# Routed expert layer of a six-stage macaron block: contiguous stores with an indirect read-back in place of an indirect scatter with a contiguous read-back

## The chip, the cores and the metric

The kernel runs on one core of one Trainium2 chip. The metric is the device time of one execution in microseconds. The core has five engines with queues of their own: TensorE (PE), VectorE (DVE), ScalarE (ACT), GpSimd (POOL) and SyncE (SP), which here only starts transfers. POOL starts the indirect transfers, whose row addresses come from a table in on-chip memory.

## The reference, cut to what matters

2048 tokens (8 x 256) of width 128 pass six stages: a gated expert layer, an attention, the gated expert layer again, a plain expert layer, an RWKV layer, and the plain expert layer again. Each stage adds its result to x. The change touches the two plain expert layers (stages 4 and 6). Such a layer computes, with layer norms ahead of it and behind it:

```python
probs = softmax(flat @ gate_W)                     # 8 experts
topk_w, topk_idx = top_k(probs, 2)                 # two experts for each token
topk_w = topk_w / topk_w.sum(axis=-1, keepdims=True)
out = 0.5 * gelu(flat @ shared_W + shared_b)
for e in range(8):
    h = gelu(flat @ W1[e] + b1[e])                 # 128 -> 512
    out = out + combine[:, e:e + 1] * (h @ W2[e] + b2[e])   # 512 -> 128
out = layernorm(out) * gamma + beta
```

## The kernel before, in words

**Routing.** Each of the 2048 tokens has two (token, expert) pairs, 4096 in all. The pairs are sorted by expert into slots; each expert's run of slots is filled up to a multiple of 128. That gives 39 tiles of 128 slots (`NTILE`), and each tile belongs to one expert. VectorE works out `pos`, the slot of each pair, and from it, with one-hot products on TensorE, the inverse tables: `gidx` (which token row a slot reads) and `sidx` (which pair a slot holds, or a number out of range for a filler slot).

**The tile loop.** All 39 tiles go through the engines in a pipeline:

- POOL gathers the 128 normalised token rows of a tile from device memory into `xg` (`gather`, L374 to L383).
- SP loads the tile's expert weights (514.5 KB) into a ring of seven places (`tile_weights`, L325). From tile 7 on it first waits until the tile seven earlier has left its last product (semaphore `_ysb`).
- PE transposes `xg` (L650), multiplies by the first weight (L661, "up"), ScalarE applies GELU, PE multiplies by the second (L669, "down"), ScalarE adds the bias into `yt`, PE transposes back (L676, four tiles late), and VectorE copies the tile to `yo` (L843). All 39 output tiles have a place of their own in `yo`.
- POOL writes the 128 rows of each output tile to the rows of `y_rows` that belong to their pairs (`scatter`, L385 to L390).

In the two plain layers POOL's program is written as all 39 gathers, then all 39 scatters (L413 to L417). `xg` has 39 places there. In the gated layers (stages 1 and 3), which the change leaves as they are, gathers and scatters alternate and `xg` is a ring of six.

**The tail.** `y_rows` is then in the order of the pairs. When all 39 scatters have landed, SP reads it back with eight contiguous loads of 256 KB (four blocks b of 512 tokens, two picks k; L362 to L367) into `y_in`. For each block VectorE adds both picks, times their weights, onto `sh_tok` (`mixed`, L862 to L871), takes the moments (L297 to L302), POOL computes the inverse deviation with a power (`rstd_pool`, L283 to L286), and VectorE normalises, scales and adds to x (`out_norm`, L882 to L890). VectorE's order is: moments of blocks 0 and 1, norm of 0, moments of 2, norm of 1, moments of 3, norm of 2, norm of 3. The next stage, or the final stores, wait for the blocks of x in turn.

Of the kernel before, what the change touches and what calls it, by code (L numbers as in the profile page):

```python
# [4 lines left out]
F32 = mybir.dt.float32  # L5
R32 = mybir.dt.float32r
U32 = mybir.dt.uint32
# [23 lines left out]
PLACES, PLAG, OUT, HIDS = 7, 7, 4, 12  # L31
# [49 lines left out]
def signals_of_one_use(kind, what):  # L81
    if kind in ("glu", "mlp"):
        per = {"_up": HC * NTILE, "_act": HC * NTILE, "_hid": HC * NTILE, "_dn": HC * NTILE, "_gT": NTILE, "_xt": NTILE,
               "_ysb": NTILE, "_yT": NTILE, "_yo": NTILE, "_xn_out": 16 * NBLK, "_logits": 1, "_scattered": 16 * NTILE, "_incl": 1, "_offs": 1,
               "_te": 1, "_pos": 1, "_onehot": PIECES, "_table": 1, "_idx": 1, "_gap": 1, "_tanh": 1}
        places = WSLOTS if kind == "glu" else PLACES
        for i in range(places):
            per[f"_w_in{i}"] = 16 * turns_of(places, i)
        for i in range(XSLOTS):
            per[f"_xg_in{i}"] = 16 * turns_of(XSLOTS, i)  # L90
        for b in range(NBLK):
            per[f"_y_in0{b}"] = per[f"_y_in1{b}"] = 16
        return per.get(what, NBLK)
    return NBLK
# [27 lines left out]
def build_program(nc, x_in, glu_pack, glu_gate, glu_gate_b, mlp_pack, mlp_gate, mlp_shared, mlp_rows,  # L122
                  attn_pack, rwkv_pack, rwkv_cols, out, stages=("glu", "attn", "glu", "mlp", "rwkv", "mlp")):
    ctx = ExitStack()
    with ctx:
# [76 lines left out]
        pos_i = sb("pos_i", [P, 2 * NT], I32)  # L202
        pos_a = sb("pos_a", [P, 2 * NT], I32)
# [16 lines left out]
        def shared_place(*tensors):  # L220
# [6 lines left out]
            ("xg", [P, NTILE, D], F32), ("xt", [P, 4, TS], F32), ("act_ring", [P, 4, TS], F32),  # L227
# [113 lines left out]

        def moe_sp(sp, n, st, m):
# [18 lines left out]
            if feeds(n):  # L361
                sp.wait_ge(sem("rwkv_w_ready"), 11)  # L362
# [7 lines left out]
        def xg_place(m, j):  # L370

            return j if not m.gated else j % XSLOTS

        def gather(pool, n, st, m, j):  # L374
            slot = j % XSLOTS
            if j >= XSLOTS and not m.gated:
                pool.wait_ge(sem(st + f"_xg_in{slot}"), st.at(f"_xg_in{slot}", 16 * (j // XSLOTS)))
            elif j >= XSLOTS:
                pool.wait_ge(sem(st + "_gT"), st.at("_gT", j - XSLOTS + 1))
            pool.indirect_dma_start(  # L380
                out=xg[:, xg_place(m, j), :], out_offset=None, in_=xn_dram.ap()[:, :],
                in_offset=bass.IndirectOffsetOnAxis(ap=gidx[:, j:j + 1], axis=0)).then_inc(
                sem(st + f"_xg_in{slot}"), 16)  # L383

# [19 lines left out]
        def moe_pool(pool, n, st, m):  # L404
# [6 lines left out]
            if not m.gated:  # L411
                for j in range(NTILE):
                    gather(pool, n, st, m, j)  # L413
                for j in range(NTILE):
                    scatter(pool, n, st, m, j)
                for b in range(NBLK):
                    rstd_pool(pool, st, "_out", b, b % 2)  # L417
                return
            for j in range(XSLOTS):
                gather(pool, n, st, m, j)  # L420
            for j in range(NTILE):
                if j + XSLOTS < NTILE:
                    gather(pool, n, st, m, j + XSLOTS)
                if j >= BEHIND:
                    scatter(pool, n, st, m, j - BEHIND)
            for j in range(NTILE - BEHIND, NTILE):
                scatter(pool, n, st, m, j)
# [212 lines left out]
        def plain_tiles_pe(pe, n, st, m):  # L640
            def tile_in(j):
# [8 lines left out]
                nc.tensor.transpose(turned_in(j), xg[:, j, :], ident[:, :]).then_inc(sem(st + "_gT"), 1)  # L650
# [79 lines left out]
        def moe_dve(v, n, st, m):  # L730
# [84 lines left out]
            nc.vector.tensor_scalar(gidx[:, :], sidx[:, :], NT * P - 1, None, ALU.bitwise_and).then_inc(sem(st + "_idx"), 1)  # L815

# [45 lines left out]
            def mixed(b):  # L862
                for k in range(2):
                    v.wait_ge(sem(st + f"_y_in{k}{b}"), st.at(f"_y_in{k}{b}", 16))
# [974 lines left out]
```

## Time and profile before

| | us |
|---|---|
| median of 3 runs | 1007.37 |
| the three runs | 1001.86, 1007.83, 1007.37 |
| the profiled execution | 1001.86 |
| its span, first to last instruction | 1000.1 |
| busy: PE / DVE / ACT / POOL | 766.3 / 528.4 / 471.1 / 422.0 |

The profile is one execution. "Busy" is the sum of an engine's instructions without overlap; a high share says that the engine works much, not that it sets the end. What sets the end is read stage by stage from the chain of waits and the timeline. An indirect transfer appears twice: POOL is busy about 1 us while it writes the addresses out, and the data lands later. The idle time in square brackets behind a timeline row is that of the engine just before the row, with what ended it; "issue" means nothing that the profile shows.

### The profile page before, as it was taken

Reading aid. Unit: us, or ns where it says so; the run is one execution under the profiler, and the core shown is the slowest. Engines: PE = TensorE matmul, PEld = TensorE weight load, DVE = VectorE, ACT = ScalarE, POOL = GpSimd, SP = SyncE. Lnnn points to the kernel's source line nnn. Section 1 sums busy time; section 2 is a strip of 40 time slices with the busy share of each in tenths; the row PEclk is TensorE's granted clock in tenths of the full one; section 3 lists DMA queues with packets and bytes.
Section 4 is the critical chain, followed back from the end, with each engine's and each line's share of the span. In section 5 each row is a group of like instructions: output and inputs, shape, how many; then the busy total and the mean of one; then the engine's idle time right before and its main releaser. Section 6 shows DMA issues by size and latency. Waiting matters only on the chain.

```text
span 1000.1 us, 17434 instructions
## 1 busy us (share of the span) xinstructions
PE 766.3 (77%) x5348; PEld 679.3 (68%) x5348; DVE 528.4 (53%) x1591; ACT 471.1 (47%) x1323; POOL 422.0 (42%) x442
## 2 busy tenths in 40 slices
PE   5599994577989877399996799993076897899920
PEld 5599994467777665399995669993033566699910
DVE  5556555687576552655554571211979934711118
ACT  3166663335443443066663317772047644177710
POOL 2266652023222221166762117776183401277751
PEclk9599998788989999599998558997577998599965
DMA  5689994262505001479994246992100001479922
GB/s 156 185 270 317 316 306 133 65 154 57 137 1 137 1 1 43 164 234 313 320 296 159 101 153 208 289 318 73 58 0 1 1 1 43 158 236 278 315 80 73
DMA packets 60651, 153.78 MB, mean 154 GB/s; under 512 B 11082, under 2 KB 29459, under 8 KB 60560
## 3 DMA queue, kind: packets, MB, share of 16 engines
q1 hardware_dynamic: 50576, 134.03, 41.8%
q0 software_dynamic: 9984, 18.65, 6.9%
q8 instruction: 44, 0.72, 0.3%
q14 instruction: 47, 0.39, 0.1%
HBM read 134.21 MB, written 20.25 MB: 154 GB/s over the span
## 4 chain that ended last, share of the span: by engine, by line
PE 62%; DVE 22%; issue 4%; POOL 4%; DMA 4%; ACT 3%; SPq 0%; POOLq 0%; ACTq 0%; DVEq 0%
PE bank L661 7%; PE bank L605 7%; PE bank L607 7%; PE bank L669 7%; PE bank L615 7%; PE bank L1137 3%; PE bank L1127 2%; DVE stats L297 2%; DVE sh_tok L867 2%; POOL y_rows L387 2%; PE bank L583 2%; PE bank L540 2%; PE bank L1100 2%; PE bank L1462 2%; DMA y_in<-y_rows 2%
## 5 line engine op out<-in xcount | busy, mean ns | idle before, releaser
L380 POOL DMA_INDIRECT xg<-xn_rows,gidx x156 | 150.4, 964 | 182.7 <-DVE gidx L815 84.2
L387 POOL DMA_INDIRECT y_rows<-yo,sidx x156 | 155.4, 996 | 71.2 <-issue 40.4
L837 DVE SCALAR_TENSOR_TENSOR hid<-bank,weights,act_ring 128x128 f32<-128x128 f32 x312 | 109.5, 351 | 111.5 <-ACT act_ring L470 111.2
L470 ACT ACTIVATE act_ring<-bank,weights 128x128 f32<-128x128 f32 x312 | 114.7, 368 | 74.3 <-DVE hid L837 41.8
L661 PE MATMUL bank<-xt,weights 128*128 128x128 f32 x624 | 123.5, 284 | 2.7 <-ACT xt L497 2.7
L605 PE MATMUL bank<-xt,weights 128*128 128x128 f32 x624 | 123.1, 279 | 1.0 <-ACT xt L463 0.7
L607 PE MATMUL bank<-xt,weights 128*128 128x128 f32 x624 | 122.5, 279 | 0.0
L615 PE MATMUL bank<-hid,weights 128*128 128x128 f32 x624 | 120.6, 275 | 0.0
L843 DVE COPY yo<-bank 128x128 f32<-128x128 f32 x156 | 44.7, 286 | 143.5 <-PE bank L676 137.7
L669 PE MATMUL bank<-hid,weights 128*128 128x128 f32 x624 | 119.7, 277 | 0.0
L661 PEld LDWEIGHTS bank<-xt,weights 128*128 128x128 f32 x624 | 98.0, 200 | 3.2 <-ACT xt L497 3.2
L605 PEld LDWEIGHTS bank<-xt,weights 128*128 128x128 f32 x624 | 96.3, 195 | 1.9 <-ACT xt L463 1.3
L607 PEld LDWEIGHTS bank<-xt,weights 128*128 128x128 f32 x624 | 96.6, 196 | 0.0
L615 PEld LDWEIGHTS bank<-hid,weights 128*128 128x128 f32 x624 | 94.9, 192 | 0.4 <-DVE hid L837 0.4
L669 PEld LDWEIGHTS bank<-hid,weights 128*128 128x128 f32 x624 | 95.0, 194 | 0.0
L960 POOL TENSOR_TENSOR probs<-probs,rowinv 116x512 f32<-116x512 f32 x36 | 40.4, 1122 | 120.4 <-DVE rowinv L1233 120.4
L504 ACT ACTIVATE hid<-bank,weights 128x128 f32<-128x128 f32 x312 | 89.3, 381 | 0.6
L285 POOL TENSOR_TENSOR rstd<-var_eps,neghalf 128x4 f32<-128x4 f32 x16 | 17.5, 1092 | 117.7 <-DVE var_eps L302 117.7
L1467 PE MATMUL bank<-ident,xn_tok 128*128 128x128 f32 x32 | 6.0, 318 | 55.0 <-DVE xn_tok L1592 45.1
L511 ACT ACTIVATE yt<-bank,weights 128x128 f32<-128x128 f32 x78 | 28.7, 368 | 37.9 <-PE bank L669 37.9
L1467 PEld LDWEIGHTS bank<-ident,xn_tok 128*128 128x128 f32 x32 | 4.2, 160 | 59.4 <-issue 46.8
L553 PE MATMUL bank<-ident 128*128 128x128 f32 x128 | 24.2, 349 | 25.6 <-DVE x_tok L867 15.9
(234 smaller groups left out, 1592.6 us busy)
## 6 DMA issues: line engine op xcount, KB each, us to landing
weights<-glu_pack SPq DMA_DIRECT2D x78, 772.5 KB
weights<-mlp_pack SPq DMA_DIRECT2D x78, 514.5 KB, 5.6
v_sb<-v_rows SPq DMA_DIRECT2D x48, 180.0 KB, 6.2
y_in<-y_rows SPq DMA_DIRECT2D x32, 256.0 KB, 5.3
xn_rows<-xm_tok SPq DMA_DIRECT2D x16, 256.0 KB, 2.4
v_rows<-vd SPq DMA_DIRECT2D x16, 256.0 KB, 3.0
xg<-xn_rows,gidx POOLq DMA_INDIRECT x156
y_rows<-yo,sidx POOLq DMA_INDIRECT x156
```

The lines of the kernel that those rows point to most:

```text
L380: pool.indirect_dma_start(out=xg[:, xg_place(m, j), :], out_offset=None, in_=xn_dram.ap()[:, :], in_offset=bass.IndirectOffsetOnAxis(ap=gi ...
L387: pool.indirect_dma_start(out=y_dram.ap()[0:2 * NT * P, :], out_offset=bass.IndirectOffsetOnAxis(ap=sidx[:, j:j + 1], axis=0), in_=yo[:, j ...
L470: act.activation(act_ring[:, k % 4, :], banks[k % 4][:, 0:TS], m.func, bias=weight(m, j, m.bias_act + c, 1)).then_inc(sem(st + "_act"), 1)
L504: act.activation(hid[:, k % HIDS, :], banks[j % 3][:, c * TS:(c + 1) * TS], m.func, bias=weight(m, j, m.bias_act + c, 1)).then_inc(sem(st ...
L605: nc.tensor.matmul(banks[k % 4][:, TS:2 * TS], weight(m, j, c * P, P), xt[:, j % 2, :], start=True, stop=True)
L607: nc.tensor.matmul(banks[k % 4][:, 0:TS], weight(m, j, 512 + c * P, P), xt[:, j % 2, :], start=True, stop=True).then_inc(sem(st + "_up"), 1)
L615: nc.tensor.matmul(YD[j % 2], weight(m, j, 1024 + c * P, P), hid[:, k % 4, :], start=c == 0, stop=c == HC - 1).then_inc(sem(st + "_dn"), 1)
L661: nc.tensor.matmul(banks[j % 3][:, c * TS:(c + 1) * TS], weight(m, j, c * P, P), xt[:, j % 4, :], start=True, stop=True).then_inc(sem(st + ...
L669: nc.tensor.matmul(YD[j % 2], weight(m, j, 512 + c * P, P), hid[:, k % HIDS, :], start=c == 0, stop=c == HC - 1).then_inc(sem(st + "_dn"), 1)
L837: nc.vector.scalar_tensor_tensor(hid[:, k % 4, :], banks[k % 4][:, TS:2 * TS], weight(m, j, m.bias_lin + c, 1), act_ring[:, k % 4, :], ALU ...
L843: nc.vector.tensor_copy(yo[:, j, :], YO if m.gated else turned_out(j)).then_inc(sem(st + "_yo"), 1)
L960: pool.tensor_tensor(pr, pr, rowinv[0:ROWS, u % 4, :].unsqueeze(2).broadcast_to([ROWS, 8, KEYS]), ALU.mult).then_inc(sem(st + "_probs"), 1)
```

## The change

In the two plain layers only:

1. The output tiles are no longer scattered by POOL. SP stores each tile `yo[j]` contiguously, in slot order, to rows 128j to 128j+127 of `y_rows` (`store`). The stores stand in SP's program between the weight loads, eight tiles behind (`PBEHIND`), and the last eight after the last weight load.
2. The read-back is indirect: VectorE leaves the slot numbers as `pos_u`, and POOL fetches, for each pick and each group of 128 tokens, the 128 rows from their slots (`fetch`): 32 indirect fetches of 64 KB in place of eight loads of 256 KB. POOL waits for all stores before the first fetch. The power of a block stands behind the fetches of the next block.
3. The gathers use the ring of six places in `xg`, as in the gated layers: gather j+6 waits for the transpose of tile j. `xg` shrinks from 39 places to 6.

```diff
+        def store(sp, n, st, m, j):
+            sp.wait_ge(sem(st + "_yo"), st.at("_yo", j + 1))
+            sp.dma_start(y_dram.ap()[TS * j:TS * (j + 1), :], yo[:, j, :]).then_inc(sem(st + "_scattered"), 16)
...
+            if not m.gated:
+                for j in range(NTILE):
+                    tile_weights(sp, n, st, m, j)
+                    if j >= PBEHIND:
+                        store(sp, n, st, m, j - PBEHIND)
+                for j in range(NTILE - PBEHIND, NTILE):
+                    store(sp, n, st, m, j)
+                return
...
-            if j >= XSLOTS and not m.gated:
-                pool.wait_ge(sem(st + f"_xg_in{slot}"), st.at(f"_xg_in{slot}", 16 * (j // XSLOTS)))
-            elif j >= XSLOTS:
+            if j >= XSLOTS:
                 pool.wait_ge(sem(st + "_gT"), st.at("_gT", j - XSLOTS + 1))
...
+        def fetch(pool, n, st, m, b, k, t):
+            u = NT * k + t
+            pool.indirect_dma_start(
+                out=y_in[:, k, t, :], out_offset=None, in_=y_dram.ap()[:, :],
+                in_offset=bass.IndirectOffsetOnAxis(ap=pos_u[:, u:u + 1], axis=0)).then_inc(
+                sem(st + f"_y_in{k}{b}"), 16)
...
-            if not m.gated:
-                for j in range(NTILE):
-                    gather(pool, n, st, m, j)
-                for j in range(NTILE):
-                    scatter(pool, n, st, m, j)
-                for b in range(NBLK):
-                    rstd_pool(pool, st, "_out", b, b % 2)
-                return
...
+            pool.wait_ge(sem(st + "_scattered"), st.at("_scattered", 16 * NTILE))
+            pool.wait_ge(sem(st + "_pos"), st.at("_pos", 1))
+            if feeds(n):
+                pool.wait_ge(sem("rwkv_w_ready"), 11)
+            for b in range(NBLK):
+                for k in range(2):
+                    for t in range(TPB * b, TPB * (b + 1)):
+                        fetch(pool, n, st, m, b, k, t)
+                if b:
+                    rstd_pool(pool, st, "_out", b - 1, (b - 1) % 2)
+            rstd_pool(pool, st, "_out", NBLK - 1, (NBLK - 1) % 2)
```

VectorE's wait in `mixed` counts four fetches for each pick and block instead of one load, and one copy (`pos_u`, 32 columns) is added behind `gidx` (behind L815 before).

POOL's program in stage 4 before, from the powers of the entry norm to those of the exit norm. L380 are the gathers, L387 the scatters.

```order
L407 TENSOR_TENSOR scale_in<-var_eps,neghalf 128x4 x4
L380 DMA xg<-xn_rows,gidx 128x128 x39
L387 DMA y_rows<-yo,sidx 4096x128 x39
L285 TENSOR_TENSOR rstd<-var_eps,neghalf 128x4 x4
L1306 TENSOR_TENSOR rstd<-var,neghalf 128x8
```

The same place after the change. L386 are the gathers, L394 the fetches.

```order
L421 TENSOR_TENSOR scale_in<-var_eps,neghalf 128x4 x4
L386 DMA xg<-xn_rows,gidx 128x128 x39
L394 DMA y_in<-y_rows,pos_u 128x128 x16
L286 TENSOR_TENSOR rstd<-var_eps,neghalf 128x4
L394 DMA y_in<-y_rows,pos_u 128x128 x8
L286 TENSOR_TENSOR rstd<-var_eps,neghalf 128x4
L394 DMA y_in<-y_rows,pos_u 128x128 x8
L286 TENSOR_TENSOR rstd<-var_eps,neghalf 128x4 x2
L1327 TENSOR_TENSOR rstd<-var,neghalf 128x8
```

The 39 scatters have left POOL, and 32 fetches stand between the last gather and the powers, two of which now stand between fetches.

SP's program at the end of stage 4's weight loads before: the last load, the read-back, and the first rows of stage 6.

```order
L331 ISA
L331 DMA weights<-mlp_pack 128x1029
L366 DMA y_in<-y_rows 128x512 x8
L345 DMA xn_rows<-xm_tok 128x512 x4
L330 TENSOR_LOAD te_i
```

The same place after the change: the last two weight loads, each with a store behind it.

```order
L332 DMA weights<-mlp_pack 128x1029
L346 DMA y_rows<-yo 128x128
L331 TENSOR_LOAD te_i
L331 ISA x2
L332 ISA
L332 DMA weights<-mlp_pack 128x1029
L346 DMA y_rows<-yo 128x128 x9
L351 DMA xn_rows<-xm_tok 128x512 x4
```

The eight loads of the read-back have left SP's queue; from tile 8 on each weight load has a store of the tile eight earlier behind it, and eight stores end the stage.

## Rows read from the trace of the kernel before

**Rows 1.** The page: its span, and the chain that ended last by line.
```profile
span 1000.1 us, 17434 instructions
...
PE bank L661 7%; PE bank L605 7%; PE bank L607 7%; PE bank L669 7%; PE bank L615 7%; PE bank L1137 3%; PE bank L1127 2%; DVE stats L297 2%; DVE sh_tok L867 2%; POOL y_rows L387 2%; PE bank L583 2%; PE bank L540 2%; PE bank L1100 2%; PE bank L1462 2%; DMA y_in<-y_rows 2%
```
**Rows 2.** Windows of stage 4: busy by engine (instructions), PE clock, DMA share, GB/s.
```profile
610.00:630.00 20.00, 20.00 (x182) 20.00 (x181) 4.31 (x17) 15.64 (x62) 15.13 (x17) 1.00 0.96 312
630.00:650.00 20.00, 20.00 (x182) 20.00 (x182) 4.40 (x16) 15.67 (x61) 15.12 (x17) 1.00 0.95 276
650.00:660.00 10.00, 8.13 (x71) 7.80 (x70) 1.12 (x4) 5.91 (x24) 7.56 (x9) 1.00 0.97 347
...
685.00:730.00 45.00, 0.80 (x4) 0.71 (x4) 27.65 (x113) 0.00 (x0) 15.87 (x22) 0.53 0.17 54
```
**Rows 3.** Timeline of stage 4's tail: start, length, engine, line, tiles, idle before.
```profile
684.17 0.29 DVE L843 COPY yo<-bank 128x128 f32<-128x128 f32 x1 [0.39 <-PE bank L676]
...
694.36 0.98 POOL L387 DMA_INDIRECT y_rows<-yo,sidx  x1 [0.30 <-issue]
696.48 3.67 SPq L366 DMA_DIRECT2D y_in<-y_rows  x8
...
699.60 2.32 DVE L867 SCALAR_TENSOR_TENSOR sh_tok<-y_in,w_tok,sh_tok 128x128 f32<-128x128 f32 x8 [15.14 <-DMA y_in<-y_rows]
...
715.79 2.31 DVE L867 SCALAR_TENSOR_TENSOR sh_tok<-y_in,w_tok,sh_tok 128x128 f32<-128x128 f32 x8
...
719.70 1.03 POOL L285 TENSOR_TENSOR rstd<-var_eps,neghalf 128x4 f32<-128x4 f32 x1 [5.18 <-DVE var_eps L302]
...
723.88 0.69 DVE L889 TENSOR_TENSOR x_tok<-x_tok,sh_tok 128x512 f32<-128x512 f32 x1
```
**Rows 4.** Timeline of stage 6's tail: the last output tile and the last VectorE instruction.
```profile
955.76 0.29 DVE L843 COPY yo<-bank 128x128 f32<-128x128 f32 x1 [0.39 <-PE bank L676]
...
996.55 0.69 DVE L889 TENSOR_TENSOR x_tok<-x_tok,sh_tok 128x512 f32<-128x512 f32 x1
```
**Rows 5.** Groups of POOL instructions: stage 4 (605:646, 647:696), stage 1 (60:140).
```profile
L380 POOL DMA_INDIRECT xg<-xn_rows,gidx x33 | 31.2, 944 | 10.1 <-issue 10.1
...
L387 POOL DMA_INDIRECT y_rows<-yo,sidx x38 | 37.4, 983 | 11.6 <-issue 10.1 <-DVE yo L843 1.5
...
L380 POOL DMA_INDIRECT xg<-xn_rows,gidx x28 | 27.2, 973 | 16.8 <-PE bank L596 16.8
```
**Rows 6.** Stage 4's first gathers beside VectorE, and all gathers (min/median/max ns).
```profile
595.03 0.18 DVE L815 TENSOR_SCALAR gidx<-sidx 128x40 uint32<-128x40 uint32 x1
...
595.74 0.68 DVE L826 TENSOR_TENSOR x_tok<-x_tok,half_beta 128x512 f32<-128x512 f32 x1
596.29 1.05 POOL L380 DMA_INDIRECT xg<-xn_rows,gidx  x1 [32.99 <-issue]
...
597.65 1.13 POOL L380 DMA_INDIRECT xg<-xn_rows,gidx  x1 [0.30 <-issue]
...
601.65 0.94 POOL L380 DMA_INDIRECT xg<-xn_rows,gidx  x1 [0.30 <-issue]
...
L380 POOL DMA_INDIRECT xg<-xn_rows,gidx x156: 941/947/1413, 42.1 to 916.8; - x156
```
**Rows 7.** The chain of waits at the second gather: from its start to its landing.
```profile
597.65 2.67 DMA xg<-xn_rows,gidx
```
**Rows 8.** Stage 4's loop: output tiles five apart, a late product, weight loads, their landing.
```profile
629.90 0.29 DVE L843 COPY yo<-bank 128x128 f32<-128x128 f32 x1 [1.52 <-PE bank L676]
...
639.93 0.29 DVE L843 COPY yo<-bank 128x128 f32<-128x128 f32 x1 [1.38 <-PE bank L676]
...
655.48 0.46 PE L661 MATMUL bank<-xt,weights 128*128 128x128 f32 x2 [0.98 <-ACT xt L497]
...
583.14 89.54 SPq L331 DMA_DIRECT2D weights<-mlp_pack  x39
...
DMA to landing us min/median/max: 5.0/5.5/9.5
```

More of the change, by code:

```diff
@@ L28 @@
 BEHIND = 3
-PLACES, PLAG, OUT, HIDS = 7, 7, 4, 12
+PLACES, PLAG, PBEHIND, OUT, HIDS = 7, 7, 8, 4, 12
 GLU_COLS = 3 * 512 + 2 * HC + 1
@@ L91, in signals_of_one_use @@
         for b in range(NBLK):
-            per[f"_y_in0{b}"] = per[f"_y_in1{b}"] = 16
+            per[f"_y_in0{b}"] = per[f"_y_in1{b}"] = 16 if kind == "glu" else 16 * TPB
         return per.get(what, NBLK)
@@ L202, in build_program @@
         pos_i = sb("pos_i", [P, 2 * NT], I32)
+        pos_u = sb("pos_u", [P, 2 * NT], U32)
         pos_a = sb("pos_a", [P, 2 * NT], I32)
@@ L360, in moe_sp @@
                 sp.wait_ge(sem("v_zero"), 16 * 2)
-            if feeds(n):
-                sp.wait_ge(sem("rwkv_w_ready"), 11)
             for b in range(NBLK):
@@ L423, in moe_pool @@
                     gather(pool, n, st, m, j + XSLOTS)
-                if j >= BEHIND:
+                if m.gated and j >= BEHIND:
                     scatter(pool, n, st, m, j - BEHIND)
-            for j in range(NTILE - BEHIND, NTILE):
-                scatter(pool, n, st, m, j)
+            if m.gated:
+                for j in range(NTILE - BEHIND, NTILE):
+                    scatter(pool, n, st, m, j)
+                return
+            pool.wait_ge(sem(st + "_scattered"), st.at("_scattered", 16 * NTILE))
[9 more added lines that the diff above has]
+            rstd_pool(pool, st, "_out", NBLK - 1, (NBLK - 1) % 2)
         def moe_act(act, n, st, m):
@@ L649, in tile_in @@
                     pe.wait_ge(sem(st + "_xt"), st.at("_xt", j - 2))
-                nc.tensor.transpose(turned_in(j), xg[:, j, :], ident[:, :]).then_inc(sem(st + "_gT"), 1)
+                nc.tensor.transpose(turned_in(j), xg[:, slot, :], ident[:, :]).then_inc(sem(st + "_gT"), 1)
             def up(j, c):
@@ L815, in moe_dve @@
             nc.vector.tensor_scalar(gidx[:, :], sidx[:, :], NT * P - 1, None, ALU.bitwise_and).then_inc(sem(st + "_idx"), 1)
+            if not m.gated:
+                nc.vector.tensor_copy(pos_u[:, :], pos[:, :, :].rearrange("p k t -> p (k t)")).then_inc(sem(st + "_pos"), 1)
             v.wait_ge(sem(st + "_tanh"), st.at("_tanh", 1))
@@ L863, in mixed @@
                 for k in range(2):
-                    v.wait_ge(sem(st + f"_y_in{k}{b}"), st.at(f"_y_in{k}{b}", 16))
+                    v.wait_ge(sem(st + f"_y_in{k}{b}"), st.at(f"_y_in{k}{b}", 16 if m.gated else 16 * TPB))
                     for t in range(TPB * b, TPB * (b + 1)):
```

6 lines of the change are left out of this document (2 added, 4 removed).

## The prediction

> **What bounds the kernel now.** I read the page first. Its chain of work by line [rows 1] is mostly matrix lines; of the lines that the change touches it has the scatters (POOL y_rows L387, 2% of the span) and the read-back (DMA y_in<-y_rows, 2%). So the plain layers are not one case: there is a loop in which TensorE sets the pace, and a tail in which POOL, the transfers and VectorE do. The windows say it plainly [rows 2]: from 610 to 650 us PE is busy all 40 us at full clock, and from 685 to 730 it is busy 0.80 us of 45.
>
> The timeline gives the tail of stage 4 [rows 3]. VectorE copies the last output tile until 684.46. POOL is then far behind with its scatters: the last one starts at 694.36, 9.9 us later. Its rows have landed by 696.48, when SP starts the read-back, and VectorE begins at 699.60 and ends the layer at 723.88 + 0.69 = 724.57. From the last output tile to the end of the layer that is 724.57 - 684.46 = 40.1 us, of which the last 25.0 us are VectorE without a pause. In stage 6 the same stretch is 997.24 - 956.05 = 41.2 us [rows 4], and the final store ends 2.86 us later with the span at 1000.1 [rows 1].
>
> In the loop one output tile leaves every (639.93 - 629.90) / 5 = 2.01 us [rows 8]. The transfers are nearly full meanwhile (DMA share 0.95 to 0.97, and (20 x 312 + 20 x 276 + 10 x 347) / 50 = 305 GB/s over 610 to 660 [rows 2]), and twice in stage 4 PE starts an up product late, the second time by 0.98 us [rows 8]. The trace names ScalarE's copy, but that was done; what was late are the weights, whose landing takes 5.5 us as a rule and 9.5 at most.
>
> **The change part by part.** I price the tail anew, from the end of the last output copy (684.46) to the end of the last norm.
>
> *Stores.* The 39 scatters leave POOL: its backlog of 9.9 us is gone. What is late next is the store of the last tile. The nearest row is the final store of x, 2.86 us from VectorE's end to the end of the span, for 256 KB; bounds 2.1 us (a scatter's 694.36 to 696.48) and 2.9. I take 2.8.
>
> *First fetch.* POOL starts 0.3 us (its usual gap [rows 3]) to 1.1 us (gidx ready at 595.21, gather at 596.29 [rows 6]) after its release. I take 0.8, since this is POOL's first transfer after a wait, as there.
>
> *The fetches.* This is the large term. A fetch is an indirect read of 128 rows of 512 B, the same shape as a gather. POOL's time for a gather is 0.944 us in a quiet stretch and 0.973 beside a busy VectorE in stage 1 [rows 5], plus a gap of 0.30. The first gathers of stage 4 ran beside a VectorE that never paused: from 596.29 to 601.65 are four of them, 1.34 us each [rows 6]. In the new tail VectorE has 25.0 / 4 = 6.2 us of work for a block that takes POOL over 11, so I take 1.29 us for a fetch, between 1.25 and 1.34. POOL issues one after the other, so the last of 32 starts 31 x 1.29 = 40.0 us after the first. Bounds: 31 x 1.25 = 38.8, and 31 x (1.13 + 0.30) = 44.3 if each is as slow as the gather at 597.65.
>
> *The powers between fetches.* Two of the four stand ahead of the last eight fetches: 1.03 us each [rows 3] and some 0.15 to start, 2.4 us (2.2 at the least). At the most POOL pays on top the 0.8 us that its first gather took beyond the usual gap, each time it turns from one kind to the other: 4.0.
>
> *Landing.* From start to landed a gather took 2.67 us [rows 7]; I take 2.7, with 2.6 and 2.8 as ends.
>
> *VectorE behind the last fetch.* Before, the last block took from 715.79 to 724.57, 8.8 us [rows 3]. Of its eight additions four (the first pick, half of 2.31) are done by then: 7.6 us. The power of block 3 starts at 719.70 and ends 1.3 us ahead of its use, so it stays hidden. The other blocks are hidden too: eight fetches and a power take 11.5 us against VectorE's 6.2.
>
> Sum of the new tail: 2.8 + 0.8 + 40.0 + 2.4 + 2.7 + 7.6 = 56.3 us, against 40.1 in stage 4 and 41.2 in stage 6: +16.2 and +15.1, together +31.3 us. Low bounds: 2.1 + 0.3 + 38.8 + 2.2 + 2.6 + 7.6 = 53.6, or +25.9 for both. High: 2.9 + 1.1 + 44.3 + 4.0 + 2.8 + 7.6 = 62.7, or +44.1.
>
> *The loop.* PE, ACT and DVE do the same. The gathers in a ring wait for the transpose six tiles earlier, so each has 6 x 2.01 = 12 us to land. Before, gather j waited for the landing of gather j-6 and still never stalled (gaps of 0.30 only [rows 5], 7.5 us for six), so landing takes under 7.5 us even in the full stretch: hidden. SP issues a transfer in less than half a microsecond (eight in 3.67 us [rows 3]), so two a tile of 2.01 us find room. Behind a store on SP stands the next weight load. Store j-8 needs the output of tile j-8, which PE turns back at the head of its step j-4; load j+1 needs `_ysb` of tile j-6, whose last down product stands in step j-4 too, but at its third chunk. So the store is ready first and delays nothing; if it did, the load's lead of some 8.8 us (4.4 tiles) would shrink by part of a tile.
>
> The bytes in the full stretch do change. Per tile the stores and the gathers now move 2 x 65.5 KB with 527 KB of weights. Before, gathers ran ahead at 1.25 us and scatters lagged behind the weights: when the last weight load is issued at 672.7 [rows 8], some 20 of the 39 scatters are out, now some 30 stores. Ten times 65.5 KB at 305 GB/s is 2.15 us of transfer time more in the full stretch. The lead hides part of it, and the two late products (some 1.9 us together) may move or go. Bounds -1.9 and +3; I take +0.5 a stage, near the middle, +1 in all. The `pos_u` copy (under 0.2 us on VectorE like its neighbour [rows 6]) stands beside gathers that POOL has just begun: nothing.
>
> Sum: 31.3 + 1 = +32.3 us. On the profiled execution, 1001.86 + 32.3 = 1034.2; on the median of the runs shown, which lies 5.5 above it, 1039.7. I say 1036, nearer to the execution that all rows come from.
>
> **A rule that speaks against the change.** The gathers beside a busy VectorE took up to 1.41 us for the usual 0.95 [rows 6]. The Trainium skill, page "SBUF — State Buffer", section "SBUF: two separate sides", says that a transfer issued by GpSimd has its descriptors written by GpSimd's own cores, and that these are locked out while VectorE holds the port pair both share; its example is a transfer of about 620 ns that takes about 3100 beside such a copy. By that rule the fetches would be slowed each time VectorE mixes and normalises beside them, and the stores, now on SP, would be immune. This trace agrees in kind with far smaller amounts: the gathers that met VectorE's long operations took 1.05 and 1.13 us. An estimate by the page's example alone: were half of the 62 counted fetches to take 3.1 us, that would be 31 x 1.8 = 56 us more, and a time near 1090.
>
> **The rivals.** *The port is the bound.* Where VectorE's operations on `y_in`, `sh_tok` and `x_tok` run beside fetches, each fetch pays like the worst four gathers and more: 1.43 us in place of 1.29 gives 31 x 0.14 = 4.3 us a stage, 1036 + 8.7 = 1045. For it: the maximum of 1.41 us [rows 6]. Against: the gathers in stage 1's loop, where VectorE has four products and a copy to do in every tile, took 0.973 on average [rows 5].
>
> *The loop turns transfer-bound.* Each tile needs 527 + 131 = 658 KB; at 305 GB/s that is 2.16 us for 2.01 of PE. Over the 32 tiles behind the seven preloaded, 4.8 us a stage, less the 0.5 counted: 1036 + 8.6 = 1045. For it: DMA share 0.96 and two late products already. Against: single windows reach 312 and 347 GB/s [rows 2], and the ring gives each load time to spare.
>
> *The other side: the read-back hides.* Could POOL hand out eight fetches and a power in the 6.2 us that VectorE needs for a block, (6.2 - 1.2) / 8 = 0.63 us a fetch, VectorE alone would set the tail: 2.8 + 0.8 + 7 x 0.63 + 2.7 + 25.0 = 35.7 us, which is 4.4 and 5.5 less than before, and the time 1001.86 - 9.9 + 1 = 993. Up to a fetch of (40.1 - 16.3) / 31 = 0.77 us the tail of stage 4 would be no longer than before. For it: the 32 reads depend on nothing but the stores, and only POOL's issue keeps them apart; SP issued its eight loads in 3.67 us. Against: the shortest of 156 gathers took 0.941 us, and then its gap [rows 6].
>
> That the change doesn't do what it says is excluded by the order of the instructions.
>
> **How the numbers follow.** Forecast 0.72, each of the two slower rivals 0.12, the hidden read-back 0.02, and 0.02 for something in between that cancels the loss. The measurement of this kernel can tell about 1% from no change. All but the last two cases lie over 2% above it: slower 0.96, same 0.02, faster 0.02. The range: low, 1001.86 + 25.9 - 2 = 1026; high, the 1045 of either rival and some of the 5.5 us by which the runs differ: 1049. It leaves out both rivals at once, all high bounds at once (1001.86 + 44.1 + 6 = 1052) and the hidden read-back.
>
> **What would show each step.** In the profile after: a group of 64 fetches of 0.95 to 1.0 us with gaps of 0.30; POOL busy nearly without pause for 42 to 43 us from some 3.6 us after the last `yo` copy; VectorE waiting for y_in in each block; a tail of 56 us in both layers; the loop within 1 us of its length; weights landing within the lead. A tail near 40 us would prove the forecast wrong in its main term; fetch durations of 1.1 and more would show the port; late up products spread over the loop would show the transfers.

## The result, and the profile after

The changed kernel takes 1031.62 us (median of five runs, 1030.32 to 1036.45) against 1007.37 us for the kernel before (five runs, 1001.86 to 1008.1). The ratio is 1.0254, with a 95% interval of 1.0213 to 1.0295: slower. The forecast was 1036, with a range of 1026 to 1049. Medians in this document leave out single runs that lie far above the others of the same kernel, such as one of the four of e3, at 1119.82 us.

The page of the changed kernel's first profiled execution: the span, the chain of work by engine, and the group of the fetches (busy us, mean ns of one, idle time before them and what ended it). L394 are the new fetches; the scatters of the plain layers (L387) are gone.

```profile
span 1047.3 us, 17407 instructions
...
PE 60%; DVE 18%; POOL 8%; issue 6%; DMA 3%; ACT 3%; SPq 0%; ACTq 0%; POOLq 0%; DVEq 0%
...
L394 POOL DMA_INDIRECT y_in<-y_rows,pos_u x64 | 62.1, 971 | 64.7 <-DMA y_rows<-yo 46.2
```

The timeline of the same execution around stage 4's tail. L864 is the copy that was L843 before, L888 the additions (before L867), L910 the last step of the norm (before L889).

```profile
699.74 0.29 DVE L864 COPY yo<-bank 128x128 f32<-128x128 f32 x1 [0.39 <-PE bank L695]
...
701.84 0.94 POOL L394 DMA_INDIRECT y_in<-y_rows,pos_u  x1 [21.96 <-DMA y_rows<-yo]
...
743.37 0.95 POOL L394 DMA_INDIRECT y_in<-y_rows,pos_u  x1 [0.30 <-issue]
...
752.83 0.69 DVE L910 TENSOR_TENSOR x_tok<-x_tok,sh_tok 128x512 f32<-128x512 f32 x1
```

From the end of the last output copy to the end of the last norm: 753.52 - 700.03 = 53.5 us, against 40.1 before [rows 3]. POOL starts its last fetch 41.5 us after its first. That stretch is the change's main cost.

The span of 1047.3 us must not be compared with the 1000.1 of before. It is longer than any of the 39 timed runs on record (1023.11 to 1040.66), and part of it comes from code that the change leaves alone. Here is the loop of stage 1, a gated layer, in the windows (busy time and instructions of PE, PEld, DVE, ACT, POOL; granted clock; DMA share; GB/s), first of the changed kernel, then of the kernel before:

```profile
60.00:160.00 100.00, 99.25 (x838) 95.02 (x838) 51.46 (x168) 55.15 (x193) 61.22 (x62) 1.00 0.91 294
```

```profile
60.00:160.00 100.00, 99.73 (x895) 99.57 (x893) 57.74 (x179) 67.67 (x207) 61.49 (x62) 1.00 0.90 294
```

In the same 100 us there are 838 matrix products in place of 895, and the two gated loops took 128.3 and 130.6 us for 120.4 and 120.2 before. Two further profiles of the changed kernel had 119.6 to 120.0 us there. So the sums below go by the second of these, "the changed kernel, third time", with a span of 1033.4 us. Its tails are those of the first profile to within 0.15 us.

### The profile page after: what moved, and what is told of

The parts are those of the page before. It is cut to its first block, busy times and chain, and to the rows that moved or that the text cites. A ratio compares the mean times of both kernels' runs of the same rounds, so it can differ in the third digit from the quotient of the medians.

```text
span 1047.3 us, 17407 instructions
## 1 busy us (share of the span) xinstructions
PE 775.0 (74%) x5348; PEld 678.7 (65%) x5348; DVE 524.0 (50%) x1593; ACT 453.1 (43%) x1323; POOL 407.8 (39%) x428
## 3 DMA queue, kind: packets, MB, share of 16 engines
q1 hardware_dynamic: 59504, 134.95, 40.1%
## 4 chain that ended last, share of the span: by engine, by line
PE 60%; DVE 18%; POOL 8%; issue 6%; DMA 3%; ACT 3%; SPq 0%; ACTq 0%; POOLq 0%; DVEq 0%
PE bank L624 8%; PE bank L680 7%; PE bank L626 7%; PE bank L688 7%; PE bank L634 6%; POOL y_in L394 5%; PE bank L1158 3%; PE bank L1148 2%; PE bank L602 2%; PE bank L1121 2%; PE bank L1483 2%; PE bank L559 1%; PE bank L1484 1%; DVE stats L298 1%; DVE rowmax L1241 1%
## 5 line engine op out<-in xcount | busy, mean ns | idle before, releaser
L386 POOL DMA_INDIRECT xg<-xn_rows,gidx x156 | 150.3, 964 | 231.2 <-DVE gidx L834 84.2
L624 PE MATMUL bank<-xt,weights 128*128 128x128 f32 x624 | 128.3, 288 | 6.2 <-ACT xt L482 3.3
L680 PE MATMUL bank<-xt,weights 128*128 128x128 f32 x624 | 124.5, 286 | 4.3 <-issue 2.5
L626 PE MATMUL bank<-xt,weights 128*128 128x128 f32 x624 | 122.6, 279 | 0.0
L864 DVE COPY yo<-bank 128x128 f32<-128x128 f32 x156 | 44.7, 286 | 152.0 <-PE bank L695 77.0
L680 PEld LDWEIGHTS bank<-xt,weights 128*128 128x128 f32 x624 | 98.9, 202 | 4.9 <-issue 2.6
L401 POOL DMA_INDIRECT y_rows<-yo,sidx x78 | 79.7, 1022 | 55.3 <-issue 28.5
L523 ACT ACTIVATE hid<-bank,weights 128x128 f32<-128x128 f32 x312 | 89.2, 382 | 0.6 <-issue 0.2
L394 POOL DMA_INDIRECT y_in<-y_rows,pos_u x64 | 62.1, 971 | 64.7 <-DMA y_rows<-yo 46.2
L981 POOL TENSOR_TENSOR probs<-probs,rowinv 116x512 f32<-116x512 f32 x36 | 40.4, 1121 | 119.9 <-DVE rowinv L1254 119.9
```

The costliest lines, as they stand in the source:

```text
L386: pool.indirect_dma_start(out=xg[:, slot, :], out_offset=None, in_=xn_dram.ap()[:, :], in_offset=bass.IndirectOffsetOnAxis(ap=gidx[:, j:j ...
L394: pool.indirect_dma_start(out=y_in[:, k, t, :], out_offset=None, in_=y_dram.ap()[:, :], in_offset=bass.IndirectOffsetOnAxis(ap=pos_u[:, u: ...
L401: pool.indirect_dma_start(out=y_dram.ap()[0:2 * NT * P, :], out_offset=bass.IndirectOffsetOnAxis(ap=sidx[:, j:j + 1], axis=0), in_=yo[:, j ...
L523: act.activation(hid[:, k % HIDS, :], banks[j % 3][:, c * TS:(c + 1) * TS], m.func, bias=weight(m, j, m.bias_act + c, 1)).then_inc(sem(st ...
L624: nc.tensor.matmul(banks[k % 4][:, TS:2 * TS], weight(m, j, c * P, P), xt[:, j % 2, :], start=True, stop=True)
L626: nc.tensor.matmul(banks[k % 4][:, 0:TS], weight(m, j, 512 + c * P, P), xt[:, j % 2, :], start=True, stop=True).then_inc(sem(st + "_up"), 1)
```

## The experiments

**What the stretches are.** Each plain layer is split in the timeline at the first gather, the end of the last output copy and the end of the last norm. "Between" runs from the end of stage 4 to the first gather of stage 6: the RWKV layer and stage 6's entry, which no kernel here alters. All in us, one profiled execution each. The seven rows from "changed, first profile" to e7 have the same loop, with the stores on SP (e4 without the ring); beyond that only their tails differ:

| kernel | loop 4 | tail 4 | between | loop 6 | tail 6 | span |
|---|---|---|---|---|---|---|
| before, first profile | 88.2 | 40.1 | 144.1 | 87.4 | 41.2 | 1000.1 |
| before, e5 | 88.7 | 39.6 | 144.1 | 88.1 | 40.4 | 999.0 |
| before, e11 | 89.1 | 39.3 | 144.0 | 87.9 | 40.9 | 999.1 |
| before, e12 | 88.4 | 39.7 | 151.1 | 86.6 | 41.7 | 1006.3 |
| changed, first profile | 90.6 | 53.5 | 142.7 | 93.2 | 53.6 | 1047.3 |
| changed, e1 | 91.3 | 53.5 | 150.9 | 88.2 | 53.6 | 1036.8 |
| changed, e9 | 88.6 | 53.6 | 150.4 | 87.0 | 53.5 | 1033.4 |
| e4 all gathers ahead | 89.4 | 53.5 | 143.0 | 90.3 | 53.6 | 1030.2 |
| e2 half the fetches | 88.6 | 34.7 | 151.8 | 90.7 | 34.9 | 1003.1 |
| e3 eight direct loads | 89.2 | 29.7 | 143.8 | 92.3 | 29.7 | 982.6 |
| e7 32 direct loads | 87.9 | 30.7 | 143.2 | 92.0 | 30.7 | 988.1 |
| e6 stores twice | 91.0 | 53.4 | 151.0 | 91.0 | 53.4 | 1038.5 |
| e10 the same again | 91.2 | 53.6 | 151.5 | 92.8 | 53.5 | 1041.7 |
| e8 before, alternating | 101.0 | 32.5 | 142.9 | 100.5 | 32.4 | 1005.2 |

**e1, the changed kernel again.** No edit.

> The changed kernel once more, unedited, for a second profile: in the first one the gated loops (stages 1 and 3), whose code did not change, took 128.3 and 130.6 us against 120.4 and 120.2 before. Theory (the loss is the 32 fetches in each tail): tails of 53 to 54 us from the last yo copy to the last norm, gated loops back at 120 to 122 us, span 1025 to 1036. Rival (the change slows the transfers everywhere, for instance by where its tiles now lie): gated loops at 128 us or more again, and they carry a good part of the loss.

1038.49 us, one run. Tails of 53.5 and 53.6 us, gated loops of 119.8 and 119.9. The tail repeats; the long gated loops do not. The span of 1036.8 lies just above the range that I had named.

**e2, half the fetches.** Only the first pick is fetched, and its rows serve for both, so the sum over the two experts is replaced by one expert's row twice.

```diff
-                for k in range(2):
-                    for t in range(TPB * b, TPB * (b + 1)):
-                        fetch(pool, n, st, m, b, k, t)
+                for t in range(TPB * b, TPB * (b + 1)):
+                    fetch(pool, n, st, m, b, 0, t)
...
```

> Half the fetches: only the first pick is fetched, and VectorE adds it twice, so the second pick is left out of the result. Theory (POOL hands out one fetch after the other, 1.27 us each): 16 fetches fewer in each tail, but all eight additions of the last block now stand behind its last fetch: 16 x 1.27 - 1.2 = 19.1 us less a stage, 38 us less than the changed kernel, about 993 us. Rival (a fixed wait for stores and landings, not the number of fetches): under 10 us less, above 1021.

998.06 us (ten runs, 994.37 to 1006.46), 0.9904 of before (0.9878 to 0.9929). The tails shrink to 34.7 and 34.9 us, by 18.8 each: 16 fetches at 1.25 to 1.28 are 20.0 to 20.5, less the 1.2 us of the last block's first four additions, which now stand behind the last landing too. The time is 5 us above the 993 that I had expected, and that is not in the tails; in this profile stage 6's loop took 90.7 us. The tail follows the number of indirect transfers that POOL issues.

**e3, the same bytes read by SP.** The fetches are taken out, and SP reads the rows in eight contiguous loads behind the same stores, as before. The permutation back into the order of pairs is left out.

```diff
+                sp.wait_ge(sem(st + "_scattered"), st.at("_scattered", 16 * NTILE))
...
+                for b in range(NBLK):
+                    src = y_dram.ap()[0:2 * NT * P, :].rearrange("(k p t) d -> p k t d", k=2, p=P)[:, :, TPB * b:TPB * (b + 1), :]
+                    for k in range(2):
+                        sp.dma_start(y_in[:, k, TPB * b:TPB * (b + 1), :], src[:, k, :, :]).then_inc(
+                            sem(st + f"_y_in{k}{b}"), 16)
                 return
...
-                for k in range(2):
-                    for t in range(TPB * b, TPB * (b + 1)):
-                        fetch(pool, n, st, m, b, k, t)
```

> Stores by SP as in the changed kernel, but the read-back is again eight contiguous loads by SP, so the rows are not put back in the order of the tokens. Theory (fetches cost what they take on POOL, and the scatter backlog of 9.9 us was the only gain to be had): tail = 1.8 for the store, 3.1 for the first load, 25 us of VectorE = 30 us against 53.7, 24 us less a stage, about 984 us; 20 us below the kernel before. Rival (the stores on SP's queue cost in the loop as much as the backlog gave): about 1000 to 1007, as before.

984.34 us (three runs, 980.96 to 987.61), 0.977 of before (0.9716 to 0.9823). The timeline of its tail in stage 4 (L865, L889 and L911 are the copy, the additions and the last step):

```profile
683.94 0.29 DVE L865 COPY yo<-bank 128x128 f32<-128x128 f32 x1 [0.38 <-PE bank L696]
685.79 3.64 SPq L374 DMA_DIRECT2D y_in<-y_rows  x8
688.96 2.31 DVE L889 SCALAR_TENSOR_TENSOR sh_tok<-y_in,w_tok,sh_tok 128x128 f32<-128x128 f32 x8 [4.73 <-DMA y_in<-y_rows]
...
713.24 0.69 DVE L911 TENSOR_TENSOR x_tok<-x_tok,sh_tok 128x512 f32<-128x512 f32 x1
```

A tail of 713.93 - 684.23 = 29.7 us, 25.0 of it VectorE without a pause (688.96 to 713.93), as in [rows 3]. So the contiguous stores alone would have taken away the backlog of 9.9 us and more; what turned that into a loss of 13.5 us is the indirect read. The rows also part two terms that I had lumped: SP is let go 1.56 us after the last copy's end, which is the store's landing, where POOL's first fetch stands at 1.80.

**e7, 32 direct loads of 64 KB.** As e3, but with the fetches' number and size, so that only the kind of transfer differs. The permutation is left out here too.

```diff
+                        for t in range(TPB):
+                            sp.dma_start(y_in[:, k, TPB * b + t, :], src[:, k, t, :]).then_inc(
+                                sem(st + f"_y_in{k}{b}"), 16)
...
```

> The contiguous read-back by SP again, but cut into 32 loads of 64 KB, as many and as large as the fetches, still without putting rows in the order of the tokens. Theory (the price is POOL's issue of an indirect fetch, 1.25 us each, not the number of transfers): SP issues one in under 0.45 us, eight in 3.4, so the first block is there some 2 us later than with eight large loads and VectorE sets the rest: 2 us a stage more than with eight, about 990 us. Rival (32 small transfers are slow whoever issues them): near the changed kernel, above 1015.

987.06 us (984.0 to 990.18), 0.98 of before (0.975 to 0.985). Tails of 30.7 us: 32 transfers in place of eight cost 1.0 us more, not the 2 that I had put.

```profile
688.34 0.29 DVE L866 COPY yo<-bank 128x128 f32<-128x128 f32 x1 [0.39 <-PE bank L697]
690.20 15.03 SPq L375 DMA_DIRECT2D y_in<-y_rows  x32
693.52 1.14 DVE L890 SCALAR_TENSOR_TENSOR sh_tok<-y_in,w_tok,sh_tok 128x128 f32<-128x128 f32 x4 [4.89 <-DMA y_in<-y_rows]
```

SP issues the 32 in 15.03 us, 0.47 each, against POOL's 1.28. That is below the 0.77 us at which, by the prediction's third rival, the tail would be no longer than before. Number and size of the transfers are not the cause. What is left is the engine that issues them and their indirect kind; no run parts these two, as none has POOL issue direct loads.

**e4, no ring for the gathers.** The changed kernel with 39 places in `xg`, each gather waiting for the landing of the gather six before, as before the change.

```diff
-            ("xg", [P, XSLOTS, D], F32), ("xt", [P, 4, TS], F32), ("act_ring", [P, 4, TS], F32),
+            ("xg", [P, NTILE, D], F32), ("xt", [P, 4, TS], F32), ("act_ring", [P, 4, TS], F32),
...
-            if j >= XSLOTS:
+            if j >= XSLOTS and not m.gated:
+                pool.wait_ge(sem(st + f"_xg_in{slot}"), st.at(f"_xg_in{slot}", 16 * (j // XSLOTS)))
+            elif j >= XSLOTS:
...
```

> The changed kernel with part 3 undone: xg has 39 places again and POOL gathers all tiles up front. Theory (the ring costs nothing, as each gather has 12 us to land): as the changed kernel, 1029 to 1034. Rival (the ring's gathers arrive late at the start or under load and lengthen the loop): 3 to 8 us faster than the changed kernel.

1031.74 us (1024.57 to 1033.77), 1.0223 of before (1.0169 to 1.0278): the changed kernel's own time. Tails 53.5 and 53.6. The ring neither costs nor gives anything that can be measured.

**e6 and e10, more bytes in the loop.** The transfer rival, pushed: 31 of the 39 output tiles are stored a second time, 2.0 MB more in each loop, 6.5 us of transfer at the 314 GB/s that the changed kernel's windows show. e10 is e6 once more.

```diff
+            if j < 31:
+                sp.dma_start(y_copy.ap()[TS * j:TS * (j + 1), :], yo[:, j, :]).then_inc(sem(st + "_copied"), 16)
```

> The changed kernel with the stores of tiles 0 to 30 issued twice, the second time into another buffer in device memory that nobody reads: 31 x 65.5 KB = 2.0 MB more in each plain loop. Theory (the loop runs with nearly full transfers, so bytes added there make weights late): 2.0 MB at 305 to 320 GB/s is 6.5 us a stage, of which the loads' lead hides a little; 8 to 13 us more in all than the changed kernel, about 1041 us, the loops 94 to 96 us. Rival (the lead hides it, the late products have another cause): loops of 88 to 92 us as in the changed kernel, and the time within 3 us of it.

> The kernel with doubled stores once more, for a second profile: its time lay 11 us above the changed kernel, as the bytes would make it, but its profiled loops took 91.0 us each against 88 to 91 without the second stores, and the RWKV stage, which is not touched, 151 us against 143. Theory (the lead hides the added bytes, the rest is the RWKV stage's TensorE clock): loops under 92.5 us again. Rival (the added bytes lengthen the loops): 94 us or more in at least one of them.

e6: 1042.51 us (1040.39 to 1046.17), 1.0373 of before (1.0324 to 1.0422), 7.9 us more than the changed kernel's 1034.66 in e9 (another chip; in e9 the ratio to before is 1.0267); e10: 1043.64, one run. The loops are 91.0, 91.0, 91.2 and 92.8 us, mean 91.5, where e1 and e9 have 91.3, 88.2, 88.6 and 87.0, mean 88.8. But the seven profiles of the same loop without the second stores reach from 87.0 to 93.2, mean 90.0, so that the added bytes lengthen the loop is not shown by these; on average it is 1.5 us for 6.5 us of transfers. The timed runs are slower by more than that, and the profiles do not place the rest. For e6 I had expected loops of 94 to 96 us, and that was too much; its time of about 1041 us came out. In e10 stage 6's loop falls between what the two theories named. In e10 a window of the loop has the transfers full and PE short of work:

```profile
650.00:670.00 20.00, 17.17 (x148) 16.50 (x146) 2.33 (x8) 13.57 (x54) 6.60 (x7) 1.00 1.00 299
```

The changed kernel in e9, with its own stores only, has these windows:

```profile
610.00:630.00 20.00, 20.00 (x183) 20.00 (x181) 4.30 (x17) 15.59 (x61) 10.22 (x11) 1.00 0.95 314
630.00:650.00 20.00, 20.00 (x182) 20.00 (x181) 4.20 (x15) 15.63 (x61) 9.38 (x11) 1.00 0.99 335
650.00:670.00 20.00, 19.48 (x175) 19.29 (x174) 2.91 (x10) 15.60 (x61) 6.80 (x8) 1.00 0.97 282
```

In the last of them PE is busy 19.48 us for e10's 17.17; but e6 has 18.09 there and the first profile of before, with no store on SP at all, 18.13. The three windows together carry 310 GB/s, near the 305 that I had reckoned with.

**e8, the other way round.** The kernel before, with its scatters left on POOL but written between the gathers (gather j+6, then scatter j-3, and the ring of six), as in the gated layers. It asks what POOL's transfers cost when all of them stand beside the loop.

```diff
-            if not m.gated:
-                for j in range(NTILE):
-                    gather(pool, n, st, m, j)
-                for j in range(NTILE):
-                    scatter(pool, n, st, m, j)
-                for b in range(NBLK):
-                    rstd_pool(pool, st, "_out", b, b % 2)
-                return
...
```

> The kernel before with part 3 alone: xg is a ring of six in the plain layers too, and POOL alternates a gather and a scatter (three tiles behind) as in the gated layers. Theory (POOL has 39 x 1.25 + 39 x 1.29 = 99 us of transfers to issue in whichever order, while PE needs 86, so POOL sets the end of the loop in both): the backlog behind the last tile goes, but the loop becomes longer by as much, 1006 to 1012 us. Rival (the order made the backlog): 8 us a stage faster, about 992.

1012.1 us (ten runs, 1006.95 to 1019.7), 1.0075 of before (1.0045 to 1.0106), at the upper end of what I had expected. The backlog is gone (tails of 32.5 and 32.4 us), and the loops are 101.0 and 100.5 us in place of 88. The timeline (L378 gathers, L385 scatters) has POOL without a pause but its 0.30 us gaps, and the waits of the loop show PE's transpose of `xg` (L643) waiting for it (total, times, longest):

```profile
640.77 0.97 POOL L378 DMA_INDIRECT xg<-xn_rows,gidx  x1 [0.30 <-issue]
...
642.05 1.02 POOL L385 DMA_INDIRECT y_rows<-yo,sidx  x1 [0.30 <-issue]
```

```profile
PEld bank L643 <- DMA xg<-xn_rows,gidx: 13.9, 16, 2.4
```

A gather and a scatter take 643.38 - 640.77 = 2.61 us by the next gather's start, and 39 x 2.61 = 101.8: POOL sets the loop. In the kernel before, POOL's 78 transfers last from 596.29 [rows 6] to 694.36 + 0.98 [rows 3], 99.0 us, and the loop of 88 us hides all but the last 10.9 us of them (the last one starts 9.9 us behind the last copy).

**e5, e11, e12 and e9, both kernels unedited.** They settle what the spans are to be compared with.

> The kernel before once more, unedited, for a second profile, since its first profiled execution (1001.86) is the fastest of its runs. Theory (tail +25.8 us by both changes' profiles, loops +1 to +5): the tails repeat at 40 to 41 us, and the 5 us by which most runs of before lie higher stand in the loops of the plain layers or in the RWKV stage, not in a tail. Rival (the tail of before varies): a tail of 43 us or more.

> The changed kernel unedited, timed again beside the kernel before on one chip, with a third profile. By the medians so far (1031.6 against 1007.4) the change costs 24 us, by the profiles the tails alone cost 25.8, and the plain loops look 2 us longer each against two profiles of before that both fell among its fastest runs. Theory (the loops cost nothing that a median shows): 23 to 27 us more than before. Rival (the loops cost 4 us on top): 28 us or more.

> The kernel before, unedited, for a third profile. In profiles of kernels with fetches the stretch from the end of stage 4 to the first gather of stage 6 (the RWKV stage and the next entry, untouched by the change) took 150 to 152 us in five of seven and 143 in two; in both profiles of before, at 1001.9 and 1000.8, it took 144, while most of its runs lie at 1005 to 1009. Theory (this stretch has two lengths in any kernel, by when TensorE's clock rises): if this execution comes out at 1005 or above, the stretch takes 150 us or more. Rival (the longer tail itself makes the stretch long): 144 us again whatever the time.

> As the run ahead, a fourth profile of the kernel before: the stretch from stage 4's end to stage 6's first gather at 150 us or more if the execution lies at 1005 or above (two lengths in any kernel), or 144 us whatever the time (made by the fetches).

The kernel before took 1000.81, 1000.89 and 1008.13 us in the three. The changed one took 1034.66 us in e9 (six runs, 1030.55 to 1037.49) against 1006.86 before it (eleven runs), a ratio of 1.0267 (1.0228 to 1.0307). That is 27.8 us more, between the theory (23 to 27) and the rival (28 or more) of e9, so it decides neither. e11 came out at 1000.89 and so could not test its theory; e12 did. The untouched stretch "between" has two lengths, 143 to 144 or 150 to 152 us. e1 and e9 had the long one, and one rival was that the fetches brought it about. e12 is the kernel before and has it too, so that rival falls. These are two windows behind stage 4's tail in e9, then the same in e12, then in the first profile of before:

```profile
798.00:838.00 40.00, 34.44 (x160) 22.94 (x161) 23.01 (x47) 17.07 (x28) 10.28 (x8) 0.91 0.00 1
838.00:878.00 40.00, 33.93 (x159) 26.74 (x157) 16.75 (x75) 15.39 (x31) 4.04 (x4) 0.72 0.10 34
```

```profile
784.00:824.00 40.00, 34.06 (x160) 22.61 (x160) 23.31 (x47) 17.05 (x28) 10.29 (x8) 0.91 0.00 1
824.00:864.00 40.00, 33.93 (x159) 26.93 (x158) 16.37 (x75) 15.71 (x32) 4.04 (x4) 0.72 0.09 30
```

```profile
784.00:824.00 40.00, 34.43 (x174) 23.67 (x175) 23.13 (x47) 18.37 (x30) 10.30 (x8) 0.96 0.00 1
824.00:864.00 40.00, 32.91 (x172) 26.09 (x171) 22.72 (x84) 14.68 (x31) 4.04 (x4) 0.76 0.25 80
```

The long form goes with a granted clock of 0.91 and 0.72 where the short one has 0.96 and 0.76. In the kernel before, the form changes the span by some 7 us (1006.3 against 999 to 1000), a quarter of what the change costs. So e9 is set against e12, which has the same form: 1033.4 - 1006.3 = 27.1 us, of which the tails are 13.9 and 11.8, both loops together 0.6, and the rest 0.8.

**The loops, over all profiles.** One pair makes the loops' share look smaller than it is. Over the seven profiles with stores on SP, stage 4's loop takes 89.4 us on average and stage 6's 90.5, against 88.6 and 87.5 in the four of before: 0.8 and 3.0 us more. In stage 4 the two overlap. In stage 6, with the short form ahead of it, the four with stores take 90.3 to 93.2 us and the three of before 87.4 to 88.1; with the long form, the three with stores take 87.0 to 90.7 and e12 86.6. So stage 6's loop did get longer. PE stands idle for 3.5 to 6.6 us of it, for 2.7 to 3.2 before, and part of that is one late up product: L661 in the first profile of before, L680 in e9.

```profile
925.05 0.46 PE L661 MATMUL bank<-xt,weights 128*128 128x128 f32 x2 [0.84 <-ACT xt L497]
```

```profile
962.66 0.46 PE L680 MATMUL bank<-xt,weights 128*128 128x128 f32 x2 [1.55 <-issue]
```

PE's idle time ahead of such a product is 2.97 us in e3 and 2.49 us in the first profile of the changed kernel. SP's queue in stage 6 of e9 shows one thing that may lie behind it (L332 loads weights, L346 stores):

```profile
937.70 0.33 SPq L332 DMA_DIRECT2D weights<-mlp_pack  x1
938.08 2.30 SPq L346 DMA_DIRECT2D y_rows<-yo  x1
941.13 0.33 SPq L332 DMA_DIRECT2D weights<-mlp_pack  x1
```

A store that SP as a rule issues in 0.43 us (the median) took 2.30 here, and the next weight load stood behind it: 3.43 us after the load ahead of it, for some 2.0 as a rule. Whether such stores, the added bytes, or both make the product late is not shown; no run moved the stores off SP's queue.

## Why the prediction was right, and where it was not

The tail of stage 4 in the changed kernel, third time, on which the terms are measured:

```profile
684.29 0.29 DVE L864 COPY yo<-bank 128x128 f32<-128x128 f32 x1 [0.39 <-PE bank L695]
686.38 0.94 POOL L394 DMA_INDIRECT y_in<-y_rows,pos_u  x1 [22.15 <-DMA y_rows<-yo]
687.63 0.94 POOL L394 DMA_INDIRECT y_in<-y_rows,pos_u  x1 [0.30 <-issue]
...
692.74 1.14 DVE L888 SCALAR_TENSOR_TENSOR sh_tok<-y_in,w_tok,sh_tok 128x128 f32<-128x128 f32 x4 [8.16 <-DMA y_in<-y_rows,pos_u]
...
705.11 0.94 POOL L394 DMA_INDIRECT y_in<-y_rows,pos_u  x1 [0.31 <-issue]
706.08 1.05 POOL L286 TENSOR_TENSOR rstd<-var_eps,neghalf 128x4 f32<-128x4 f32 x1
707.31 1.01 POOL L394 DMA_INDIRECT y_in<-y_rows,pos_u  x1 [0.19 <-issue]
...
712.51 1.15 POOL L394 DMA_INDIRECT y_in<-y_rows,pos_u  x1 [0.30 <-issue]
...
727.95 0.95 POOL L394 DMA_INDIRECT y_in<-y_rows,pos_u  x1 [0.30 <-issue]
...
730.61 1.14 DVE L888 SCALAR_TENSOR_TENSOR sh_tok<-y_in,w_tok,sh_tok 128x128 f32<-128x128 f32 x4 [4.26 <-DMA y_in<-y_rows,pos_u]
...
733.36 1.03 POOL L286 TENSOR_TENSOR rstd<-var_eps,neghalf 128x4 f32<-128x4 f32 x1 [3.40 <-DVE var_eps L303]
...
737.53 0.69 DVE L910 TENSOR_TENSOR x_tok<-x_tok,sh_tok 128x512 f32<-128x512 f32 x1
```

| term | forecast | measured |
|---|---|---|
| last copy's end to the first fetch | 2.8 + 0.8 = 3.6 | 686.38 - 684.58 = 1.80 |
| 31 fetches | 40.0 (1.29 each) | 41.57 - 1.9 = 39.7 (1.28 each) |
| two powers between fetches | 2.4 | 2 x (2.20 - 1.25) = 1.9 |
| landing of the last | 2.7 | 730.61 - 727.95 = 2.66 |
| VectorE behind it | 7.6 | 738.22 - 730.61 = 7.61 |
| sum | 56.3 | 53.6 |

**The main mechanism held.** POOL issues 32 indirect transfers one after the other, nothing stands beside them but VectorE's shorter work, and VectorE waits for each block. The waits of stage 4's tail say it:

```profile
DVE sh_tok L888 <- DMA y_in<-y_rows,pos_u: 28.6, 8, 8.2
```

e2 shows that the tail follows the fetches' number, e3 and e7 that the same bytes by SP cost 23 to 24 us less in each tail.

**The step that missed** is the first term, "Stores" with "First fetch": 3.6 us forecast, 1.80 measured, in both stages and all profiles of the changed kernel. I had taken 2.8 us from the final store of x, which is four times as large, though the row of a scatter, the same 64 KB, gave 2.1 [rows 3]; e3 shows 1.56 for the store itself. POOL's first fetch then starts 0.24 us after the time at which SP starts in e3, not 0.8. The 1.1 us of [rows 6] that I leaned towards also stood behind a long wait (32.99 us), so why POOL starts so much sooner here is not known. The Trainium skill, page "DMA: Bandwidth & Descriptors", section "Anatomy of one DMA — SWDGE (gpsimd) path", fits one transfer issued by GpSimd with about 2.0 us plus its bytes at 436 GB/s; an estimate by that for 64 KB is 2.15 us. The scatter's 2.1 agrees; the 1.56 is of a store that SP issued, which this fit is not for.

**The powers** were 0.5 us too dear for both: a power of 1.05 us costs 0.95 in the row of fetches, because POOL's gap before and after it is 0.03 and 0.19 us in place of 0.30. The high bound, a price for each turn from one kind of work to the other, did not come about.

Together the terms were 2.7 us too high in stage 4. The tails grew by 13.5 and 12.3 us against the first profile of before, 25.9 in all, which is the low bound that I had named (25.9) and 5.4 below the forecast of 31.3. So the mechanism was right and its size too high.

**The nearness of the number is in part luck.** The measured 1031.62 lies 4.4 us under the forecast, inside the range. But the sum was +32.3 us, and the medians differ by 24.3 us in the first comparison and by 27.8 in e9's. The forecast came as near as it did because I set it close to the profiled execution of 1001.86, the fastest of the five runs of before; the same sum on their median gives 1039.7, 8.1 too high. The terms that missed do not all point one way either: the tails grew by 25.9 in place of 31.3, the loops by some 3.8 in place of 1. Tails and loops together give 29.7 us, more than either difference of medians; what makes up for it in the timed runs is not known.

**The port rival is out.** The fetches' durations (min, median, max in ns) over both stages, and their landing:

```profile
L394 POOL DMA_INDIRECT y_in<-y_rows,pos_u x64: 940/944/1392, 686.4 to 1019.0; - x64
...
DMA to landing us min/median/max: 2.4/2.5/3.6
```

47 of the 64 take 0.94 or 0.95 us, some of them beside VectorE's additions (the additions at 692.74 run beside the fetch at 692.62, of 0.94). The other 17 run beside VectorE too, or follow a power, and take 0.97 to 1.15 us, as the row at 712.51 does, and one of them 1.39. The mean is 0.974. The rule of the prediction, that VectorE locks out transfers issued by GpSimd, agrees in kind and not in size: no fetch comes near its example's factor of five.

**The loop** was forecast at +0.5 us a stage. Over all profiles it is 0.8 in stage 4, which is not clear of the spread, and 3.0 in stage 6, which is: there this term was too small. The step behind it was that SP issues a transfer in less than half a microsecond, so that a store delays nothing; stores that took up to 2.4 us to issue (e3) show that it does not always hold. The transfer rival put 4.8 us more on each stage. Neither stage's average reaches that, so in its size it is out for stage 4; in stage 6 single profiles come near (93.2 and 92.3 us), and the slowest landing of a weight load there is 11.5 us in e3 against 8.2 in the first profile of before. The loops of e6 and e10 are longer by far less than the transfer time of the bytes added to them.

**The hidden read-back** fails as argued, by POOL's 1.25 us for each issue; e7's 0.47 us on SP shows that its condition can be met, but only by loads that are not indirect, which do not do the layer's work.

**Open.** What puts the stretch behind stage 4 into one form or the other is not known; nor why the first profile's gated loops were 8 to 10 us longer; nor what share of stage 6's longer loop comes from the stores' bytes and what from their place in SP's queue. Part of the tail differences between profiles of before (39.3 to 40.1, 40.4 to 41.7) may follow how far POOL's scatters lag at the loop's end, which was not tried by itself. No kernel here that does the whole work beats the one before.

## What to carry to other kernels

Price an indirect transfer by the time that the issuing engine needs for it (1.25 to 1.28 us for 128 rows of 512 B here), and ask first whether that stands beside the loop or behind it: 39 scatters, the last of which starts 9.9 us after the loop, were cheaper than 32 fetches that can only begin there. Which side of a permutation is indirect decides where its serial time falls: a scatter can start when its tile is done, a gather of the whole must wait for the last one. Before two spans are subtracted, compare the stretches that the change leaves alone, and take more than one profile of each kernel: by one pair (e9 and e12) the loops cost 0.6 us, by eleven profiles 3.8.

## What the hardware showed unexpectedly

- A contiguous store of 64 KB let a waiting SP go 1.56 us after the end of the copy that filled it (e3, e7), and a waiting POOL 1.80 us after (e9); the 256 KB at the end take 2.86 us [rows 1].
- A power between indirect transfers costs POOL less than its own duration: 0.95 us for 1.05.
- SP's issue of a 64 KB store takes 0.43 us as a rule and up to 2.30 us in a loop with the transfers nearly full (e9), and the weight load behind it waits.
- The same untouched stretch takes 144 or 151 us in the same kernel, at a granted clock of 0.96 or 0.91, and then 0.76 or 0.72, in its windows.
